# Scores of later units issued between the products of the transposed scores, with the row maxima taken by halves

**Trace summary.** One profiled execution on the slowest core, in us unless ns is written; L12 is line 12 of the kernel. 1 busy time (PEld: TensorE's weight loads), 2 busy tenths in 40 slices (PEclk: granted clock), 3 DMA queues, 4 the chain that ended last, 5 costly groups with the idle time before them and its releaser, 6 DMA issues. The chain is left out here.

```text
span 671.8 us, 15882 instructions
## 1 busy us (share of the span) xinstructions
PE 605.7 (90%) x5556; PEld 521.5 (78%) x5556; DVE 381.5 (57%) x1079; ACT 332.0 (49%) x904; POOL 260.0 (39%) x326
## 2 busy tenths in 40 slices
PE   7998899998799999999688799997989999859996
PEld 5677686777799999999447689996567677658995
DVE  4685636766465444435676635656557455355564
ACT  2678646894334533534176345551743444534441
POOL 4136301444644424212575367731131111237751
PEclk9999999999899999999789699999999899978999
DMA  6920000392400101002590221212000100011223
GB/s 206 317 101 0 1 1 1 113 407 77 93 29 21 26 21 25 17 13 73 217 358 10 59 85 50 48 29 69 0 2 2 64 3 2 2 33 47 56 41 106
DMA packets 31185, 47.47 MB, mean 71 GB/s; under 512 B 7714, under 2 KB 16818, under 8 KB 30850
## 3 DMA queue, kind: packets, MB, share of 16 engines
q1 hardware_dynamic: 25698, 36.35, 15.9%
q0 software_dynamic: 4000, 8.25, 5.0%
q10 hardware_dynamic: 1408, 1.84, 0.8%
HBM read 37.42 MB, written 8.99 MB: 69 GB/s over the span
## 5 line engine op out<-in xcount | busy, mean ns | idle before, releaser
L1676 ACT ACTIVATE experts_act<-experts_ps,experts_b 128x128 f32<-128x128 f32 x184 | 52.6, 368 | 77.7 <-PE experts_ps L1612 54.5
L1612 PE MATMUL experts_ps<-experts_act,experts_own 128*128 128x128 f32 x736 | 86.5, 276 | 0.0
L1612 PEld LDWEIGHTS experts_ps<-experts_act,experts_own 128*128 128x128 f32 x736 | 84.4, 193 | 0.0
L1834 PE MATMUL gated_ps_in<-gated_slots_t,gated_own 128*128 128x128 f32 x552 | 71.6, 279 | 2.1 <-DVE gated_slots_t L1933 1.2
L1834 PEld LDWEIGHTS gated_ps_in<-gated_slots_t,gated_own 128*128 128x128 f32 x552 | 65.2, 192 | 6.1 <-DVE gated_slots_t L1933 3.3
L1709 DVE COPY experts_own<-experts_w 128x2048 f32 x23 | 28.2, 1225 | 51.0 <-PE experts_ps L1612 51.0
L1505 POOL DMA_INDIRECT ffn_results<-experts_results,keep_ffn_row x21 | 23.9, 1140 | 77.9 <-DVE experts_results L1722 77.9
L1519 POOL DMA_INDIRECT gated_slots<-ffn_tokens,keep_ffn_token x46 | 44.5, 966 | 23.0 <-issue 21.1
L844 POOL TENSOR_TENSOR attention_e<-attention_e,core_inverse 128x1024 f32<-128x1024 f32 x16 | 31.5, 1968 | 53.6 <-DVE core_inverse L1028 53.6
L1907 ACT ACTIVATE gated_own<-experts_w_in 128x1024 f32 (+1 forms) x46 | 38.7, 843 | 24.1 <-POOLq L41 9.5
L1915 ACT ACTIVATE gated_gated<-gated_ps_in 128x512 f32<-128x512 f32 (+1 forms) x46 | 22.5, 490 | 53.5 <-PE gated_ps_in L1834 53.4
(11 more groups left out here) (603 smaller groups left out, 1439.8 us busy)
## 6 DMA issues: line engine op xcount, KB each, us to landing
experts_w<-in_L_ffn_W SPq DMA_DIRECT2D x1, 8192.0 KB, 24.9
experts_w_in<-in_gated_in SPq DMA_DIRECT2D x1, 4096.0 KB, 12.8
experts_w<-in_L_ffn_W SPq DMA_DIRECT2D x1, 2048.0 KB, 12.5
experts_w_out<-in_gated_out SPq DMA_DIRECT2D x1, 2048.0 KB, 17.4
combine_mine<-ffn_results SPq DMA_DIRECT2D x6, 256.0 KB, 4.5
combine_mine<-ffn_results ACTq DMA_DIRECT2D x6, 256.0 KB, 4.8
ffn_results<-ffn_xt SPq DMA_DIRECT2D x4, 256.0 KB, 10.5
experts_w_in<-in_L_ffn_gate_w SPq DMA_DIRECT2D x1, 1024.0 KB, 19.1
```

The source lines that it names most:

```text
L1612: mm = pe.matmul(ps_2[u][:, c * P:(c + 1) * P], own2[:, u, k, c * P:(c + 1) * P], act1[:, u, k, :], start=(k == 0), stop=(k == chunks - 1))
L1676: act.activation(to[:, u, c, :], source[u][:, c * P:(c + 1) * P], ACT.Gelu, bias=bias[:, bass.ds(e * chunks + c, 1)]).then_inc(done, 1)
L1834: mm = pe.matmul(ps_in[:, j % 2, c * P:(c + 1) * P], own[:, j % 2, c, :], slots_t[:, j % 2, :], start=True, stop=True)
```

**Timings so far.**

| what | value |
|---|---|
| median of 3 runs | 674.24 us (667.79 to 682.57) |
| time of the profiled execution | 673.56 us |
| span of the profiled execution | 671.8 us |
| mean granted TensorE clock in it | 0.965 |
| PE busy | 605.7 us (90%), 5556 matmuls |
| DVE busy | 381.5 us (57%) |
| ACT busy | 332.0 us (49%) |
| POOL busy | 260.0 us (39%) |
| first and last `scores` product (L3016) | 501.4 and 564.5 us |
| first and last `across` product (L3035) | 508.5 and 584.8 us |

**Reference program.**

```python
def _L3_xattn_ref(x, ...):
    ...
    attn = jnp.einsum('bhqd,bhkd->bhqk', q, k) * scale
    ...
    mask = causal_mask[None, None]
    attn0 = jnp.where(mask, 0.0, attn).reshape(1, B * H, T, T)
    attn = lax.conv_general_dilated(attn0, kernels, window_strides=(1, 1), ...).reshape(B, H, T, T)
    attn = jnp.where(mask, -jnp.inf, attn)
    p = jax.nn.softmax(attn, axis=-1)
    out = jnp.einsum('bhqk,bhkd->bhqd', p, v)
    out = out.transpose(0, 2, 1, 3).reshape(B, T, D)
    return out @ proj_W + proj_b
```

**Change tried.** On TensorE, `scores` of a whole unit is no longer issued between `across(u, 0)` and `values(u - 1)`, but for units 0 to 3. Beside `across(u, 0)`, which uses row blocks 0 and 1, the scores of unit u + 3 on row blocks 2 and 3 are issued, one product of each in turn; beside `across(u, 1)` go those of unit u + 4 on row blocks 0 and 1. Each half of the scores first waits for the maxima of the same half of the unit before. The first half of unit 4 is issued by itself in the first turn of the loop, where two of the four idle matmuls are taken out. The masks of both go ahead of the products of both. On VectorE the two maxima of a unit stand in different turns: the second half's ahead of `mix` and `update`, the first half's of the unit after behind them. The semaphore `scored` counts halves.

```diff
--- before.py
+++ after.py
@@ -2993,9 +2993,18 @@
                                       mask[rows, c, None, :].to_broadcast([Q, G, P]), start=True, stop=False,
                                       skip_group_check=True)
 
-                    def scores(u):
-                        if u >= len(units):
-                            return
+                    def score(u, g, r):
+                        b, t, j = units[u]
+                        return pe.matmul(ps[:, first_bank(u) + r, g * P:(g + 1) * P], queries[Q * r:Q * (r + 1), g, 2 * b + t, :],
+                                         keys[Q * r:Q * (r + 1), g, b, j * P:(j + 1) * P], start=(t != j), stop=True,
+                                         skip_group_check=True)
+
+                    def await_read(u, half):
+
+                        if u >= 2:
+                            pe.wait_ge(sem["tops_read"], 2 * (u - 1 if u > 2 else 0) + half + 1)
+
+                    def scores(u, halves=range(2)):
                         b, t, j = units[u]
                         if not u:
                             pe.wait_ge(sem["act_read"], sum(job[3] == "act_read" for job in jobs))
@@ -3004,39 +3013,50 @@
                             pe.wait_ge(tables.masks_made, MASK_STEPS)
                         if u == 1:
                             pe.wait_ge(*read_of("near_turn", 0))
-                        for r in range(R):
-                            if u >= 2 and r % 2 == 0:
-                                pe.wait_ge(sem["tops_read"], 2 * (u - 1 if u > 2 else 0) + r // 2 + 1)
+                        rows_of = [r for half in halves for r in (2 * half, 2 * half + 1)]
+                        for r in rows_of:
+                            if r % 2 == 0:
+                                await_read(u, r // 2)
                             if u == 2 and not r:
                                 idle_matmuls(pe, keep, ps[:, 0], 2)
                             if t == j:
                                 add_mask(below_bf, r, r)
                         for g in range(G):
-                            for r in range(R):
-                                mm = pe.matmul(ps[:, first_bank(u) + r, g * P:(g + 1) * P], queries[Q * r:Q * (r + 1), g, 2 * b + t, :],
-                                               keys[Q * r:Q * (r + 1), g, b, j * P:(j + 1) * P], start=(t != j), stop=True,
-                                               skip_group_check=True)
-                        mm.then_inc(sem["scored"], 1)
-
-                    def across(u, half):
+                            for r in rows_of:
+                                mm = score(u, g, r)
+                        mm.then_inc(sem["scored"], len(halves))
+
+                    def across(u, half, later):
+
 
                         b, t, j = units[u]
                         m = 2 * b + t
+                        beside = later if later < len(units) else None
                         pe.wait_ge(sem["misc_read"], uses.index(("top", m)) + 1)
                         if 2 * u + half:
                             pe.wait_ge(sem["exp_done"], 2 * u + half)
                         else:
                             pe.wait_ge(sem["tops_read"], 4)
-                        if t == j:
-                            for r in (2 * half, 2 * half + 1):
-                                add_mask(above_bf, 4 + r % 2, r)
+                        if beside is not None:
+                            await_read(beside, 1 - half)
+                        for k in range(2):
+                            if t == j:
+                                add_mask(above_bf, 4 + k, 2 * half + k)
+                            if beside is not None and units[beside][1] == units[beside][2]:
+                                add_mask(below_bf, 2 * (1 - half) + k, 2 * (1 - half) + k)
                         for g in range(G):
-                            for r in range(2 * half, 2 * half + 2):
-                                mm = pe.matmul(ps[:, 4 + r % 2, g * P:(g + 1) * P],
+                            for k in range(2):
+                                r = 2 * half + k
+                                mm = pe.matmul(ps[:, 4 + k, g * P:(g + 1) * P],
                                                keys[Q * r:Q * (r + 1), g, b, j * P:(j + 1) * P],
                                                centred_queries[Q * r:Q * (r + 1), m % 2, g, :], start=(t != j), stop=True,
                                                skip_group_check=True)
-                        mm.then_inc(sem["across_made"], 1)
+                                if g == G - 1 and k == 1:
+                                    mm.then_inc(sem["across_made"], 1)
+                                if beside is not None:
+                                    mm = score(beside, g, 2 * (1 - half) + k)
+                        if beside is not None:
+                            mm.then_inc(sem["scored"], 1)
 
                     def values(u):
                         if u < 0:
@@ -3069,12 +3089,13 @@
                     idle_matmuls(pe, keep, ps[:, 6], 2)
                     for u in range(len(units) + 2):
                         if not u:
-                            across(u, 0)
+                            across(u, 0, len(units))
                             idle_matmuls(pe, keep, ps[:, 6], 3)
                         misc("top", u + 2)
-                        if 0 < u < len(units):
-                            across(u, 0)
-                        scores(u + 3)
+                        if not u:
+                            scores(3)
+                        elif u < len(units):
+                            across(u, 0, u + 3)
                         if u <= len(units):
                             values(u - 1)
                         if u == 9:
@@ -3097,9 +3118,10 @@
                             route.count(pe, 0)
                             route.score(pe, 3)
                         if u < len(units):
-                            across(u, 1)
+                            across(u, 1, u + 4 if u else len(units))
                         if not u:
-                            idle_matmuls(pe, keep, ps[:, 6], 4)
+                            idle_matmuls(pe, keep, ps[:, 6], 2)
+                            scores(4, (0,))
                         turn_back(u - 1)
                         misc("project", u - 2)
                     route.turn(pe, 4, x_done)
@@ -3266,16 +3288,15 @@
                             dve.wait_ge(sem["near_kept"], 2)
                     top_steps = Tally(sem["top_steps"])
 
-                    def maximum(u):
-                        if u >= len(units):
-                            return
+                    def maximum(u, half):
+                        dve.wait_ge(sem["scored"], 2 * u + 2 if u < 3 else 2 * u + half + 1)
+                        first = first_bank(u) + 2 * half
+                        dve.tensor_reduce(top[:, u, 2 * half:2 * half + 2, :].rearrange("p r g -> p (r g)"),
+                                          ps[:, first:first + 2, :].rearrange("p r (g k) -> p (r g) k", g=G), AX,
+                                          ALU.max, negate=True).then_inc(sem["tops_read"], 1)
+
+                    def lower(u):
                         b, t, j = units[u]
-                        dve.wait_ge(sem["scored"], u + 1)
-                        for half in (1, 0) if u == 1 else (0, 1):
-                            first = first_bank(u) + 2 * half
-                            dve.tensor_reduce(top[:, u, 2 * half:2 * half + 2, :].rearrange("p r g -> p (r g)"),
-                                              ps[:, first:first + 2, :].rearrange("p r (g k) -> p (r g) k", g=G), AX,
-                                              ALU.max, negate=True).then_inc(sem["tops_read"], 1)
                         if u not in tile_ending:
                             return
                         m = tile_ending[u]
@@ -3320,13 +3341,20 @@
                                                  op0=ALU.mult, op1=ALU.add).then_inc(sem["misc_read"], 1)
 
                     for u in range(3):
-                        maximum(u)
+                        for half in (1, 0) if u == 1 else (0, 1):
+                            maximum(u, half)
+                        lower(u)
+                    maximum(3, 0)
                     for u in range(len(units) + 2):
-                        maximum(u + 3)
+                        if u + 3 < len(units):
+                            maximum(u + 3, 1)
+                            lower(u + 3)
                         mix(u - 1)
                         if u == 12:
                             route.choose(dve, 1)
                         update(u - 2)
+                        if u + 4 < len(units):
+                            maximum(u + 4, 0)
                         if u in (9, 10):
                             route.stats(dve, u - 9, x_done)
                         if u == 11:
```

**Outcome.** New time over old: 0.9888, so faster.

| | before | after |
|---|---|---|
| median of 20 runs each | 673.19 us (667.79 to 682.57) | 666.93 us (660.25 to 677.43) |
| ratio after to before | | 0.9888, 95% interval 0.9861 to 0.9915 |
| span of the profiled execution | 671.8 us | 669.1 us |
| start of the first exponential of the causal loop | 509.68 us | 515.18 us |
| from it to the start of the last one | 75.48 us | 66.18 us |

The kernel became 1.1% faster: 0.0112 x 673.19 = 7.5 us, with the interval 5.7 to 9.4 us. This ratio compares only the runs within 1.5% of the fastest of each kernel, which leaves out 7 of the 20 after (the profiled one among them) and 1 of the 20 before; the medians over all runs, in the table, differ by 6.3 us.

The account below looks back on a forecast made before the run. It took TensorE to set the causal loop's pace, with the alternation of transposed scores and exponential as lower bound. Eight turns at 0.9 us gave 7 us, less some 0.5 us in the first turn: 667 us, range 659 to 674.

Parts of the forecast that it names:

- TensorE, not the exponential, sets the pace of the loop: Causal loop: TensorE sets the pace; the alternation of transposed scores and exponential is its lower bound; ScalarE's exponentials waited 25.4 us.
- Half a unit's scores on the other two row blocks cost almost nothing: Beside each transposed half: scores there almost free, so the separate 1.1 us leaves the slot, with 0.36 us masks in diagonal units.
- TensorE goes at half rate on two row blocks: Causal loop's scores: 32 records of a whole unit took 1.17 us, 16 of one transposed half 1.16 us.
- 0.9 us for each of eight turns, 7 us: Causal loop: predicted saving per turn, since values, small transposes and projections still fill each exponential's 1.02 us; 7 us in all.
- the forecast's bound for it: Turn without masks: saves at most about 1 us, less 0.36 where the later unit's masks now precede a transposed half.
- a bound of 1.6 less 0.15 us: Diagonal turn: saves at most the 1.6 us between exponential's end and next masks, less 0.15 for the hand-over.
- this discount: All eight turns: 0.9 us counted each, because values, small transposes and projections still fill the 1.02 us of each exponential.
- 0.5 us lost in the first turn: First turn of the causal loop: the extra half of unit 4 costs some 0.5 us, taken off the 7 us.
- The strongest way to the other side, VectorE's in-order maxima holding TensorE up: First-half maximum (1.2 us) behind mix and update delays transposed halves 1.4 us in eight turns: 4 us added, 678 us.
- The gain reaches the end of the kernel: After the causal loop: its end leads straight into routing and the last experts, so the gain should reach the kernel's end.

**Why the prediction was right.**

The main cause: before, each transposed half (the eight products on two row blocks that one exponential reads) kept only two of TensorE's four row blocks busy, and the scores of a later unit then took 1.1 us of their own, which helped to put the next transposed half's masks 1.6 us behind the exponential's end. After, half a unit's scores ride on the two idle row blocks, and three turns of the loop take 16.19 us instead of 19.37 us at full clock. With the riding scores put on the same two row blocks as the transposed half, and nothing else but the order of halves changed, three turns took 22.33 us and the kernel 680.5 and 686.4 us. So it is the idle row blocks that were won. A small part is the masks: those of two diagonal units took 0.36 us each in a period before, while after only half of one unit's, 0.34 us (540.52 to 540.86 us), are still issued by themselves and not beside a transposed half's own masks; by these numbers that is about 0.4 of the 3.18 us, an estimate.

Point by point:

- *TensorE, not the exponential, sets the pace of the loop.* Right. Before, 1.6 us passed between the exponential's end and the next transposed half's masks in the diagonal turn; after, 0.13 us. After the change the alternation itself is what is left in that turn: the 2.74 us from one exponential to the next are 1.02 us of exponential, 0.13 us to the masks, 0.36 us of masks and 1.23 us from the first product to the next exponential.
- *Half a unit's scores on the other two row blocks cost almost nothing.* Right: from the first transposed product to the exponential 1.21 us passed before and 1.23 us after. The step behind it, that TensorE goes at half rate on two row blocks, was shown by issuing only one of the two halves between the transposed products: the eight products left alone took 1.16 us, as sixteen on four row blocks did, and the kernel gained nothing (671.4 against 672.4 us).
- *0.9 us for each of eight turns, 7 us.* Slightly low. One turn of each kind together gained 3.18 us, 1.06 us each. Between the two exponentials around the place where the scores had stood, the turn without masks gained 0.54 us (3.26 to 2.72); the forecast's bound for it, 1.0 us less 0.36 us for masks that now come before a transposed half, is 0.64 us. The diagonal turns gained 1.42 us (4.16 to 2.74) and 1.22 us (3.91 to 2.69), of a bound of 1.6 less 0.15 us. The forecast took 0.9 us for all, since values and small transposes still have to be issued while the exponential runs. In the diagonal turns they nearly fit into that time, so this discount was too large.
- *0.5 us lost in the first turn.* 0.34 us were (3.08 to 3.42 us between two exponentials). Together, 7.80 us of loop against a forecast of 6.5 to 7 us, and 7.5 us (5.7 to 9.4) by the measured times of the whole kernel, or 6.3 us by the medians over all runs. That the median after, 666.93 us, lies within 0.1 us of the 667 us forecast is luck: single runs spread from 660 to 677 us, and the forecast was counted from a time before that was 1 us higher than the median of 20.
- *The strongest way to the other side, VectorE's in-order maxima holding TensorE up.* It did not happen. The waits of TensorE in the three turns after (columns: who waited for whom, us in total, times, longest) hold no maximum; these two are all:

```profile
PE causal_ps L2992 <- issue: 0.5, 2, 0.4
PE causal_ps L2973 <- DVE keep_x L3340: 0.4, 1, 0.4
```

  The step had a wrong premise: it took the first half's maximum to stand behind `mix` and `update` only now, but it came after those of the turn before in the old kernel too. The order of work on VectorE had not changed at all, though the program writes it in another place; only the semaphore counts halves now. In the diagonal turn the first of the two maxima ran from 544.08 to about 545.3, and the products that needed it were issued at 545.95.
- *The gain reaches the end of the kernel.* By the runs it does: 7.5 us against 7.80 us of loop, with the interval around both. In the one profile after, the stretch from the last exponential to the end took 87.7 us against 86.6 before (669.1 - 581.36, 671.8 - 585.16). In the profiles of the three variants of the changed kernel, which leave that stretch as it is, it took 86.7 us with the scores behind (669.7 - 582.97), 86.9 us with them on the same row blocks (684.6 - 597.73) and 86.6 us with one half between (665.6 - 579.04). So nothing there takes the gain back as a rule; why the one execution lost 1 us stays open.

The Trainium skill's page "TensorE: Matmul & The Clock Gate", Part 3 on packing small matmuls, says that matmuls on distinct row groups of 32 partitions run at the same time. This case agrees: four records start within 0.02 us, and sixteen products on four row blocks take 1.11 us where on two they took 2.08 us.

**What to carry to other kernels.**

Where small matmuls use only some of TensorE's row blocks, look for independent matmuls on the other blocks and issue them product by product between the first ones: here eight products were thereby nearly free, while eight products issued alone on two row blocks cost as much as sixteen on four (1.16 and 1.17 us). Judge such a change by the period of the loop at equal granted clock, not by the two profiled spans, which differed by 2.7 us here while the loop from its first to its last exponential differed by 9.3 us (part of that by a lower clock before, 0.71 for 5.69 us). And do half of it only after asking what is left: a half that stays alone on two row blocks still costs its full 1.16 us.

**What the runs showed of the hardware that was not expected.**

In one variant TensorE did not wait for the products ahead in the program when other row blocks were free. With the eight scores of a half issued behind all eight transposed products, the first scores started 0.56 us after the first transposed product, while six of the 16 transposed records still had to start, and so in all six halves of a period (0.56 to 0.57 us); the two groups took 1.66 us together, where 1.11 us were needed with the products in turn and 2.08 us with both on the same row blocks. So the order in the program was worth 2.38 of the 3.18 us of three turns, and the kernel with the scores behind took 671.7 us, no faster than before. The expectation of 681 us failed at this step: it had priced each half at its full 1.1 us.

The Trainium skill's page "TensorE: Matmul & The Clock Gate", Part 3, under what overlaps and what doesn't, states that matmuls start in program order ("strict FIFO, no reordering"). The records of that kernel differ: scores start at 539.98 and transposed products that stand before them in the program at 540.08 and later. The measurement decides here for the starts; whether the products also end out of order, and how far ahead TensorE looks, was not measured.
